# Rows of 26 pairs turned by VectorE through a DRAM hop, and the receptance's low half taken after the second gate product

## The diff under test

From pair 6 on, the gathered rows of a pair are sent to a DRAM buffer, loaded back with 32x32 blocks exchanged, a pair after they were sent, and VectorE turns the blocks with one 128x512 transpose; TensorE's four transposes of such a pair go. The gather runs one pair earlier. In the ahead pairs ScalarE scales the previous step by maa_r (two activations), and VectorE adds the present one times (1 - maa_r), in place of a subtraction and the two mixing operations on VectorE. The receptance's low half is computed after the second gate product (`inner(2 * n + 1, 1)`) instead of before it. SyncE issues the hop beside the stores.

```diff
+YV = 6
...
+        def by_vector(n):
+
+            return n >= YV if isinstance(n, int) else True
+
+        def hops(n):
+
+            return n // 2 - YV // 2 if isinstance(n, int) else n
...
-            store_x3(0, 0, 0)
-            store_x3(1, 1, 0)
-            with sp.Fori(1, NP // 2 - 1) as i:
-                store_x3(2 * i, 0, i)
-                store_x3(2 * i + 1, 1, i)
-            store_x3(NP - 2, 0, NP // 2 - 1)
+            def send_y(n):
+
+                q = n % 2
+                for s in range(2):
+                    sp.wait_ge(gath[2 * q + s], 16 * (n // 2 + 1))
+                wait_past(sp, y_in[q], 64 * hops(n))
+                sp.dma_start(ytok[q, :, :], yrow[:, 2 * q:2 * q + 2, :].rearrange("b s d -> b (s d)"))\
+                  .then_inc(y_sent[q], 16)
+
+            def load_y(n):
+
+                q = n % 2
+                sp.wait_ge(y_sent[q], 16 * (hops(n) + 1))
+                if n >= YV + 2:
+                    sp.wait_ge(yT_mm, 2 * n - 2)
+                for i in range(4):
+                    sp.dma_start(yblk[i * Q:(i + 1) * Q, q, :].rearrange("c (f j a) -> c f j a", f=2 * K, a=Q),
+                                 ytok[q, :, :].rearrange("(j c) (f i a) -> i c f j a", c=Q, i=4, a=Q)[i])\
+                      .then_inc(y_in[q], 16)
+
+            for n in range(NP - 1):
+                if YV <= n + 4 < NP:
+                    load_y(n + 4)
+                if YV <= n + 5 < NP:
+                    send_y(n + 5)
+                store_x3(n, n % 2, n // 2)
...
-                if exists(n + 3):
+                if exists(n + 3) and not by_vector(n + 3):
                     turn_y(n + 3, 1 - q, 0, i + 2 + q)
                     if full:
                         turn_y(n + 3, 1 - q, 1, i + 2 + q)
...
-                if exists(n + 3) and not full:
+                if exists(n + 3) and not full and not by_vector(n + 3):
                     turn_y(n + 3, 1 - q, 1, i + 2 + q)
...
+            def past_r(n, p):
+
+                act.wait_ge(dx2_ready, n)
+                act.wait_ge(xr_ready, n - 1)
+                before = xs[:, pair(n, before=1)].rearrange("p (s k b) -> p s k b", s=2, k=K)
+                dx3 = dx2[p][:, :].rearrange("p (s k b) -> p s k b", s=2, k=K)
+                for k in range(K):
+                    a = act.activation(dx3[:, :, k, :], before[:, :, k, :], ACT.Copy, scale=vec[:, V_MR, k:k + 1])
+                a.then_inc(dx2_ready, 1)
...
                     state2(2 * n + 1, 1)
+                if ahead and exists(n + RA + 1, start=RA + 1):
+                    past_r(n + RA + 1, parity(q))
                 if ahead and exists(n + RA, start=RA):
                     receptance(n + RA, REC[parity(q)])
...
+            def weigh_r(n, p):
+
+                dve.wait_ge(dx2_ready, n + 1)
+                dve.wait_ge(xr_lo, n - 1)
+                xr3, dx3 = (v[p][:, :].rearrange("p (s k b) -> p s k b", s=2, k=K) for v in (xr, dx2))
+                x3 = xs[:, pair(n)].rearrange("p (s k b) -> p s k b", s=2, k=K)
+                for k in range(K):
+                    a = dve.scalar_tensor_tensor(xr3[:, :, k, :], x3[:, :, k, :], stay_r[:, k:k + 1],
+                                                 dx3[:, :, k, :], ALU.mult, ALU.add)
+                a.then_inc(xr_ready, 1)
...
+            def turn_y(n, q, done):
+
+                dve.wait_ge(y_in[q], 64 * (done + 1))
+                dve.wait_ge(yT_mm, 2 * n)
+                dve.wait_ge(ry_ready, n - 1)
+                dve.transpose(Y[q][:, :], yblk[:, q, :]).then_inc(yT_mm, 2)
...
                     inner(2 * n, 0)
                 if exists(n - 1):
                     low_x3(n - 1)
+                if exists(n + 3) and by_vector(n + 3):
+                    turn_y(n + 3, 1 - q, i + 1 + q - YV // 2)
                 if exists(n + 2):
                     gate_y(n + 2, q)
                 if exists(n + 2):
                     add_y(n + 2)
                 if exists(n):
                     add_h2(2 * n, 0)
+                if exists(n):
+                    inner(2 * n + 1, 1)
                 if ahead and exists(n + RA, start=RA):
                     low_xr(n + RA, 1 - parity(q), parity(q))
-                if exists(n):
-                    inner(2 * n + 1, 1)
                 if exists(n + 2):
                     low_x2(n + 2)
                 if exists(n):
                     add_h2(2 * n + 1, 1)
                 if ahead and exists(n + RA + 1, start=RA + 1):
-                    deltas(n + RA + 1, parity(q))
-                if ahead and exists(n + RA + 1, start=RA + 1):
-                    mix_r(n + RA + 1, parity(q), 2)
+                    weigh_r(n + RA + 1, parity(q))
...
                 wait_past(pool, gath[u], done * 16)
-                wait_past(pool, yT_mm, t - 3)
+                if n - 2 < YV:
+                    wait_past(pool, yT_mm, t - 3)
+                else:
+                    pool.wait_ge(y_sent[q], 16 * (hops(n - 2) + 1))
...
-                if exists(n + 4):
-                    for s in range(2):
-                        gather(n + 4, q, s, i + 2)
+                for m in (n + 4, n + 5):
+                    if 0 <= m < NP and (m < YV) == (m == n + 4):
+                        for s in range(2):
+                            gather(m, m % 2, s, m // 2)
```

More of the change, by code:

```diff
@@ L80, in exists, with build @@
     return end > 2 if not isinstance(m, int) else start <= m < end
-def build(nc, x, cond, ids, cmats, mats, smats, vecs, w_key, w_value, out, turned, rows, yrows):
+def build(nc, x, cond, ids, cmats, mats, smats, vecs, w_key, w_value, out, turned, rows, yrows, ytok):
     with ExitStack() as ctx:
@@ L176, in build @@
             yrow = sb("yrow", [P, 4, D])
+            yblk = sb("yblk", [P, 2, 2 * D])
             h2 = sb("h2", [P, 2, W])
@@ L179, in build @@
             leak = sb("leak", [P, K])
+            stay_r = sb("stay_r", [P, K])
             g2 = sb("g2", [P, W])
@@ L225, in build @@
         gath = [sem(f"gath{i}") for i in range(4)]
+        y_sent, y_in = [sem("y_sent0"), sem("y_sent1")], [sem("y_in0"), sem("y_in1")]
         dx2_ready, xr_ready, xr_hi, xr_lo = sem("dx2_ready"), sem("xr_ready"), sem("xr_hi"), sem("xr_lo")
@@ L1463, in _ @@
             dve.tensor_scalar(leak[:, :], vec[:, V_AL, :], -1.0, 1.0, ALU.mult, ALU.add).then_inc(leak_ready, 1)
+            dve.tensor_scalar(stay_r[:, :], vec[:, V_MR, :], -1.0, 1.0, ALU.mult, ALU.add).then_inc(leak_ready, 1)
             dve.tensor_copy(h2[:, 1, :], xs[:, 0:W]).then_inc(h2_ready, K)
@@ L1565, in _ @@
             ahead_xr(RA)
+            dve.wait_ge(leak_ready, 2)
             over_pairs(dve, pair_c)
@@ L1713 @@
     yrows = nc.dram_tensor("yrows", (NSLOT + 1, D), F32, kind="Internal").ap()
-    build(nc, *args, out, turned, rows, yrows)
+    ytok = nc.dram_tensor("ytok", (2, P, 2 * D), F32, kind="Internal").ap()
+    build(nc, *args, out, turned, rows, yrows, ytok)
     r = run_bass_kernel_spmd(nc, [laid], core_ids=[0])
```

## What the kernel has to compute

```python
x = x + gru(cond, x)                       # layer 0, serial in t
# layer 1
xprev = concat(cond, x[:, :-1])
xk = x + (xprev - x) * maa_k
xr = x + (xprev - x) * maa_r
y  = expert_out[slot]                      # relu(xk @ w_key)^2 @ w_value, gathered by token
x  = x + sigmoid(xr @ w_recept.T) * y
# layer 2, serial in t
gate = sigmoid(h @ Wh.T + x_t @ Wz.T + b); h = tanh(h * (1 - alpha) + gate * x_t)
# layer 3, serial in t
h = tanh(h @ Wh + x_t @ Wx + b)
```

## The kernel as it stood

| | |
|---|---|
| time, median of 3 | 775.61 us (775.22 to 776.02) |
| the profiled execution | 775.56 us, span 773.8 us |
| granted TensorE clock | 0.999 |
| busy: PE, DVE, ACT, POOL | 99%, 80%, 65%, 30% |
| chain that ended last | PE 92%, DVE 4%, DMA 2% |
| 560 to 580 us (ahead): PE, DVE, ACT busy of 20 us | 20.00, 17.95, 14.13; DMA share 0.39 |
| 700 to 720 us (not ahead): PE, DVE, ACT busy of 20 us | 20.00, 15.28, 14.01; DMA share 0.55 |

### Profiler output for the unedited kernel

One profiled execution on the slowest core, in us unless ns is written; L12 is line 12 of the kernel. 1 busy time (PEld: TensorE's weight loads), 2 busy tenths in 40 slices (PEclk: granted clock), 3 DMA queues, 4 the chain that ended last, 5 costly groups with the idle time before them and its releaser, 6 DMA issues.

```text
span 773.8 us, 18503 instructions
## 1 busy us (share of the span) xinstructions
PE 762.8 (99%) x6182; PEld 742.6 (96%) x6182; DVE 621.2 (80%) x1439; ACT 500.4 (65%) x1196; POOL 228.7 (30%) x233
## 2 busy tenths in 40 slices
PE   8999999999999999999999999999999999999997
PEld 8999999999999999989999999998999999999996
DVE  5788777777777777868899999988888887787773
ACT  6455655555555555677778777765766766666674
POOL 2112664333333333300000000016334344444411
PEclk9999999999999999999999999999999999999999
DMA  9956665463333333256766675423435435555543
GB/s 327 330 145 171 177 192 146 123 190 84 82 82 82 81 82 82 62 166 195 211 169 183 191 203 167 120 69 100 92 84 99 107 82 107 113 112 119 122 82 69
DMA packets 119061, 104.46 MB, mean 135 GB/s; under 512 B 72674, under 2 KB 97769, under 8 KB 118882
## 3 DMA queue, kind: packets, MB, share of 16 engines
q1 hardware_dynamic: 107970, 78.32, 35.3%
q0 software_dynamic: 10608, 24.77, 15.5%
q10 hardware_dynamic: 432, 0.79, 0.3%
HBM read 54.30 MB, written 49.68 MB: 134 GB/s over the span
## 4 chain that ended last, share of the span: by engine, by line
PE 92%; DVE 4%; DMA 2%; ACT 1%; issue 1%; SPq 0%; ACTq 0%; DVEq 0%; POOLq 0%
PE bank L461 36%; PE bank L482 31%; PE bank L620 12%; PE bank L606 11%; PE bank L652 2%; DMA wsrc<-smats 1%; DMA ein<-rows 1%; DMA yrow<-yrows,slot_i 0%; DMA rows<-ein,slot_i 0%; DMA yrows<-yo 0%; DVE xs L1485 0%; DVE wr_g L1171 0%; DVE rr L1473 0%; DVE pos L1159 0%; DVE bank L1195 0%
## 5 line engine op out<-in xcount | busy, mean ns | idle before, releaser
L461 PE MATMUL bank<-h,wm 128*128 128x128 f32 x2032 | 248.7, 275 | 0.4 <-ACT h L1045 0.3
L461 PEld LDWEIGHTS bank<-h,wm 128*128 128x128 f32 x2032 | 237.4, 192 | 1.4 <-ACT h L1045 0.8
L482 PE MATMUL bank<-xsp,wr_g 128*128 128x256 f32 x1152 | 166.4, 289 | 0.3 <-DVE wr_g L1171 0.2
L482 PEld LDWEIGHTS bank<-xsp,wr_g 128*128 128x128 f32 x1152 | 144.1, 188 | 0.8 <-DVE wr_g L1171 0.4
L1644 POOL DMA_INDIRECT yrow<-yrows,slot_i x64 | 73.2, 1143 | 212.1 <-DMA yrows<-yo 191.5
L1598 POOL TENSOR_TENSOR xs<-xs,h 128x256 f32<-128x256 f32 x63 | 45.6, 724 | 185.6 <-DVE h L1344 177.6
L620 PEld LDWEIGHTS bank<-wvr,hidr 128*128 128x128 f32 x768 | 94.3, 192 | 1.2
L620 PE MATMUL bank<-wvr,hidr 128*128 128x256 f32 x768 | 94.6, 283 | 0.0
L606 PE MATMUL bank<-einr,wkr 128*128 128x512 f32 x384 | 90.1, 390 | 0.0
L606 PEld LDWEIGHTS bank<-einr,wkr 128*128 128x128 f32 x384 | 71.1, 188 | 14.1
L1607 POOL DMA_INDIRECT rows<-ein,slot_i x64 | 75.6, 1182 | 14.6 <-issue 11.4
(11 more groups left out here) (162 smaller groups left out, 1244.9 us busy)
## 6 DMA issues: line engine op xcount, KB each, us to landing
rows<-zeros SPq DMA_DIRECT2D x4, 2048.0 KB
wkv<-w_key SPq DMA_DIRECT2D x16, 512.0 KB, 4.3
wkv<-w_value SPq DMA_DIRECT2D x16, 512.0 KB, 5.0
out<-xs SPq DMA_DIRECT2D x31, 256.0 KB, 3.2
out<-h POOLq DMA_DIRECT2D x31, 256.0 KB, 4.2
turned<-quad SPq DMA_DIRECT2D x244, 32.0 KB, 1.8
ein<-turned SPq DMA_DIRECT2D x61, 128.0 KB, 2.1
ein<-rows SPq DMA_DIRECT2D x60, 128.0 KB, 2.9
```

Source lines behind the costliest of these rows:

```text
L461: mm = pe.matmul(dst(o), w[:, k, o * P:(o + 1) * P], rhs(k), start=start and o == 0 and k == 0, stop=k == K - 1, skip_group_check=True)
L482: mm = pe.matmul(pair_of(bk)[:, o, :, :], wr_of(m)[:, m % 3, a, k, o * P:(o + 1) * P], rhs(b, k), start=not seeds and (o, k, a, b) == (0, ...
```

## On the chip

The kernel now needs 2.9% more time.

The changed kernel takes 798.15 us (796.95 to 799.27, four runs) against 775.41 us for the kernel before (four runs): 1.0291 times as long, 95% interval 1.0275 to 1.0307. The forecast was 803.5 us, range 790 to 814. The profiled execution is the longest of the four, 799.27 us with a span of 797.5 us, 23.7 us over the span of before.

What follows compares the result with a forecast made beforehand. TensorE was taken to bound the kernel in the changed stage. From 775.6 us, 8.5 for 14 late pairs, 17.5 for 12 ahead pairs and 2 for two order-only pairs gave about 803.5 us, range 790 to 814.

Steps and rivals of the forecast that it cites:

- the forecast counted 0.46, their busy time, and 12.0: TensorE, 26 pairs: four transposes removed, 0.46 us a pair; were that all, the time would fall by 12.0 us.
- The low half will come too late for TensorE: Earlier turned pairs: receptance's low half, moved behind the second gate product, ends at 581.2, 1.1 us too late for TensorE.
- An ahead pair (one with a receptance) was forecast 1.45 us longer: The 12 earlier turned pairs, with a receptance: +1.45 us a pair, 17.5 us in all.
- The parts that the forecast named for it, 1.1, 0.1 to 0.2 and 0.1: Ahead pair: low half 1.1 us late, first half 0.1 to 0.2 longer by the transpose, handover 0.1.
- The two pairs with the order alone changed: Two pairs ahead of the 12 turned ones, only VectorE's order changed: 2 us more together.
- The transpose hits VectorE where it has no slack: VectorE between a pair's two gate products, no idle time: 128x512 transpose of 0.7 to 0.85 us, second product about 0.75 later.
- +0.6 us for a late pair, 8.5 us for 14: Late pairs, without receptance: the transpose's net cost on VectorE, +0.6 us a pair, 14 pairs, 8.5 us.
- ScalarE's high half of the third layer's input did slide with VectorE, as forecast: Late pairs: the high half, which ScalarE takes ahead of the next gate, slides too; counted within the +0.6 us.
- The DRAM hop hides: The DRAM hop, issued a pair ahead, should hide, though the DMA queues get fuller; no time added.
- ScalarE's added scaling: ScalarE has room for the scaling it takes over; no time added.
- The other side, 763.6 us if the removed transposes counted in full: TensorE's reading of the low half slides into unseen slack, removed transposes count in full: 763.6 us; chance of faster 0.05.

## Review

### Why the prediction was right in its direction, and where its sizes were off

**The main cause, as measured.** The kernel became 22.7 us slower because of two positions in VectorE's order of work, each of which makes TensorE wait. The receptance's low half, moved behind the second gate product of a pair, costs 14.7 us: with that move alone in the kernel before, it took 790.3 us in place of 775.5; with the move undone in the changed kernel, 783.4 in place of 798.15. The 128x512 transpose, placed between the two gate products, costs 15.4: moved to the end of the pair, with the same DRAM hop and the same 26 transposes, the kernel took 782.7 us. With both positions mended it took 768.0 us, 7.5 under the kernel before. 775.5 - 7.5 + 15.4 + 14.7 = 798.1. The 7.5 are what is left of the work that TensorE lost: its four transposes took 0.43 us of a pair from their start to the start of the next work, 11.2 us for 26 pairs (the forecast counted 0.46, their busy time, and 12.0).

**"The low half will come too late for TensorE": held.** The forecast took from the trace before that TensorE reads the low half 0.4 us after it is made, and put its new end 1.1 us too late. In the trace after, TensorE waits 1.28 us for it in most pairs, and it starts 0.93 us after the second gate product where 0.95 was forecast. In the kernel before with that move alone, the wait is 0.75 us, as TensorE's own transposes (0.43 us) still come first there, and VectorE reaches the second gate product 0.2 us sooner. An ahead pair (one with a receptance) was forecast 1.45 us longer and is 1.14 (8.25 to 9.39). The parts that the forecast named for it, 1.1, 0.1 to 0.2 and 0.1, add to 1.3 or 1.4 only; and the second of them, a longer stretch of VectorE between the two gate products, came to 0.01 (3.86 to 3.87 us), as the transpose took the place of the low half. The two pairs with the order alone changed were put at 2 us together and cost 1.9.

**"The transpose hits VectorE where it has no slack": held.** Between the two gate products of a late pair (one without a receptance) VectorE had been busy for all but 0.16 of 3.43 us; the forecast read this as no idle time at all. With the transpose this is 3.99 us, and TensorE, freed of its transposes, waits for the state that follows.

**The step that was mis-sized: +0.6 us for a late pair, 8.5 us for 14.** It measured 0.25 a pair, 3.5 us in all. The transpose takes 0.72 us, but the next VectorE instruction starts 0.62 us after the transpose starts, where 0.75 was assumed; the time between the two gate products grew by 0.56. And the rest of the pair, from the second gate product to the next pair's first, shrank more than allowed for, from 3.41 to 3.18 us, since TensorE had done half of its sixteen recurrent weight loads before the state arrived and waited only 0.30 us for it. ScalarE's high half of the third layer's input did slide with VectorE, as forecast: it starts 2.14 us after the second gate product in both traces, and the next gate comes straight behind it in the trace after, 0.36 us after the matmuls that the gate needs had ended, which is what sets those 3.18 us.

**A term that the forecast lacked: the clock.** In two ahead pairs of the profiled execution TensorE's granted clock was 0.50 for some 3.4 us each, and they took 11.71 and 11.47 us in place of 9.4, 4.4 us more together. About 3.3 of these are work at half clock: the receptance's twelve weight loads took 1.82 and 2.44 us in place of 1.48, and the sixteen recurrent ones behind them 3.17 and 2.51 in place of 1.86. The other 1.2 is a longer wait for the low half. With them the twelve ahead pairs are 19.0 us longer in that trace, without them 14.6, where 17.5 was forecast. The two errors have opposite signs, and the total, 23.7 us more by the spans against 28 forecast, looks better than its parts; that it came so near is in part luck. The clock is no main cause of the outcome: the run whose mean clock was 1.000 took 796.95 us, 1.2 under the median.

**"The DRAM hop hides": held, to within 0.2 us a pair.** In the changed kernel the chain of waits gives 7% to DMA and 6% to GpSimd, which reads like a cost of the hop. With both positions mended the hop is the same, and the chain gives 2% to DMA, as before the change, and nothing to GpSimd, though the DMA engines are busy for 0.94 of a late stretch (0.55 before). A late pair then takes 6.57 us on average. TensorE's work without its transposes is 6.85 less 0.43 = 6.42 us, so 0.15 us a pair is left for the hop and for all else. In the ahead pairs it is 8.01 against 8.26 less 0.43 = 7.83, so 0.18. These 4 us in all have no experiment, and whose they are stays open; the trace has waits of TensorE of up to 0.33 us in these pairs, some of them for a state of the recurrences. ScalarE's added scaling, 0.89 us a pair, shows only as a wait of VectorE of 0.24 us in an ahead pair, ahead of 0.34 us in which VectorE is idle anyway.

**The other side, 763.6 us if the removed transposes counted in full: did not happen,** and even with VectorE's order mended the time stays 4.4 us above it (768.0), 0.8 of them because the transposes took 0.43 us of a pair and not 0.46. The Trainium skill, "VectorE: DVE Perf Modes", section "The three transpose paths", says that VectorE's transpose works on 32x32 blocks that stay apart and is not one 128x128 transpose; this kernel agrees in its build, as it needs the DRAM hop to bring the blocks to their places. No run here compares the two paths without the hop.

### What to carry to other kernels

When work moves from the bound engine to another, don't compare busy shares (VectorE had 10% free in the ahead stretch and 24% in the late one); look between which two deadlines of the receiving engine it lands, and put it where that engine's idle time ends the turn. For each piece that moves back in an engine's order, read from the trace when its consumer starts: here 0.4 us of slack, between the end of the receptance's low half and TensorE's reading of it, stood against a move of 1.5 us. And where two positions are suspected, try both alone and both together; that each is worth the same with and without the other (15.5 and 15.4, 14.8 and 14.7) shows that the two costs do not work through each other, and the kernel with both mended shows what is left for anything else.

### What the runs showed of the hardware that was not expected

TensorE's clock fell twice in the third stage of the changed kernel, with no gap in its work there longer than 2.2 us. In the trace of the kernel before it never fell in that stage while TensorE had work left. The kernel after, busy time by stretches (PE, PEld, DVE, ACT, POOL, granted clock, DMA share, GB/s):

```profile
622.00:624.00 2.00, 0.36 (x4) 0.17 (x2) 2.00 (x7) 1.23 (x4) 1.19 (x3) 1.00 0.75 80
624.00:626.00 2.00, 1.64 (x11) 1.64 (x12) 1.96 (x5) 0.78 (x2) 1.12 (x1) 0.85 0.66 139
626.00:628.00 2.00, 2.00 (x12) 2.00 (x11) 0.00 (x0) 1.12 (x2) 0.00 (x0) 0.50 0.72 210
628.00:630.00 2.00, 2.00 (x16) 2.00 (x16) 0.02 (x1) 0.54 (x3) 0.00 (x0) 0.80 0.82 171
```

TensorE's weight loads in the timeline around it, of five receptances (the clock falls during those of the second and the fourth), and the recurrent products right behind the second:

```profile
614.24 1.48 PEld L514 LDWEIGHTS bank<-xrs_odd,wr 128*128 128x128 f32 x12 [1.48 <-DVE xrs_odd L1215]
...
624.36 1.82 PEld L514 LDWEIGHTS bank<-xrs,wr 128*128 128x128 f32 x12 [2.19 <-issue]
626.06 3.17 PEld L493 LDWEIGHTS bank<-h,wm 128*128 128x128 f32 x16
...
635.71 1.48 PEld L514 LDWEIGHTS bank<-xrs_odd,wr 128*128 128x128 f32 x12 [1.83 <-issue]
...
645.61 2.44 PEld L514 LDWEIGHTS bank<-xrs,wr 128*128 128x128 f32 x12 [1.94 <-issue]
...
656.92 1.47 PEld L514 LDWEIGHTS bank<-xrs_odd,wr 128*128 128x128 f32 x12 [1.79 <-issue]
```

The granted clock went from 1.00 to 0.50 (2.4 to 1.2 GHz) while the engine was working again, behind gaps in the weight loads of 2.19 and 1.94 us; sixteen weight loads that take 1.86 us elsewhere took 3.17. Behind the gaps of 1.83, 1.79 and 1.48 us it stayed at 1.00. In the two turns in which it fell, the time between VectorE's two gate products was 0.25 to 0.5 us longer (618.27 to 622.62 and 639.73 to 643.85) than the 3.87 us of the turns up to there, which made these two gaps the longest; in the first of the two VectorE stood idle for 0.52 us ahead of adding the gated rows, and why stays open. The Trainium skill, "TensorE: Matmul & The Clock Gate", Part 1, names two states of the gate, half and full rate; the stretch from 626 to 628 at 0.50, with 1.00 from 622 to 624, agrees. The three other runs had mean clocks of 0.996 to 1.000 and took 0.9 to 2.3 us less. So a wait that comes back each turn can cost more than its own length: here about 1.6 us more at each fall.

The other surprise is how little VectorE's and the queues' load matters where the order is right: with both positions mended, the DMA engines are at 0.94 and VectorE at 17.87 of 20 us in a late stretch, and TensorE's matmuls still fill 20.00 of the 20 us.
